# Expert stages: a counter of their own for the second-layer biases, the first normalisation on ScalarE, the softmax between the one-hots

**Profiler page.** How to read it: one execution, slowest core, us unless ns; L and a number is a source line. 1 busy time by engine, 2 the same in 40 slices (tenths; PEclk the granted TensorE clock), 3 DMA queues, 4 the chain that set the end, 5 groups by cost and what they waited for, 6 DMA issues and landing times. The chain is left out here.

```text
span 1761.9 us, 31944 instructions
## 1 busy us (share of the span) xinstructions
PE 1313.2 (75%) x10558; PEld 1071.0 (61%) x10559; DVE 1218.3 (69%) x2086; ACT 804.7 (46%) x1183; POOL 516.5 (29%) x589
## 2 busy tenths in 40 slices
PE   0619999999999164999607999999998359862077
PEld 0308888888888134988505788888887225320066
DVE  3488866665655356976336878878888678798944
ACT  0406633333333042643105565555555036886764
POOL 0014566666663203556302322232222000000000
PEclk9859999999999686999857888888888569996589
DMA  9235732333332444743240000000000100235411
GB/s 326 94 101 170 198 53 48 50 49 52 48 52 32 130 153 130 215 109 49 28 144 13 10 9 12 9 9 9 12 9 1 54 0 1 95 127 207 143 41 56
DMA packets 103398, 134.32 MB, mean 76 GB/s; under 512 B 16144, under 2 KB 87440, under 8 KB 101520
## 3 DMA queue, kind: packets, MB, share of 16 engines
q1 hardware_dynamic: 81808, 103.33, 17.7%
q0 software_dynamic: 21504, 29.83, 10.4%
HBM read 88.43 MB, written 44.70 MB: 76 GB/s over the span
## 5 line engine op out<-in xcount | busy, mean ns | idle before, releaser
L584 ACT ACTIVATE top_x_all<-top_h_ps,top_b1T 128x256 f32<-128x256 f32 x448 | 186.0, 472 | 317.9 <-PE top_h_ps L479 289.2
L477 PE MATMUL top_h_ps<-top_xT_hi,top_w_hi 128*128 128x256 f16 x896 | 246.1, 275 | 1.7 <-DVE top_xT_lo L757 1.7
L478 PE MATMUL top_h_ps<-top_xT_lo,top_w_hi 128*128 128x256 f16 x896 | 246.0, 275 | 0.0
L479 PE MATMUL top_h_ps<-top_xT_hi,top_w_lo 128*128 128x256 f16 x896 | 245.9, 274 | 0.0
L495 PE MATMUL top_y_ps<-top_w_hi,top_x_all 128*128 x896 | 244.2, 273 | 0.3 <-DVE top_x_all L770 0.3
L497 PE MATMUL top_y_ps<-top_w_hi,top_x_all 128*128 x896 | 244.2, 273 | 0.0
L496 PE MATMUL top_y_ps<-top_w_lo,top_x_all 128*128 x896 | 244.2, 273 | 0.0
L357 POOL DMA_INDIRECT x_sum<-top_x_all,top_rows_out x112 | 187.7, 1676 | 115.3 <-POOL top_rows_out L353 82.4
L768 DVE CAST top_x_all<-top_x_all 128x512 f16<-128x512 f32 x224 | 102.1, 456 | 143.7 <-ACT top_x_all L584 129.8
L770 DVE TENSOR_TENSOR top_x_all<-top_x_all 128x512 f16<-128x512 f32 x224 | 155.2, 693 | 7.7
L342 POOL COPY top_rows_in<-top_row_of_slot 128x1 int32<-128x1 int32 (+1 forms) x112 | 97.7, 872 | 181.2 <-DVE top_row_of_slot L747 181.0
(11 more groups left out here) (289 smaller groups left out, 3116.8 us busy)
## 6 DMA issues: line engine op xcount, KB each, us to landing
top_staged<-in_L_xattn_W SPq DMA_DIRECT2D x32, 512.0 KB
top_staged<-in_L_ffn_w SPq DMA_DIRECT2D x32, 512.0 KB
up_raw<-ffn_u_all SPq DMA_DIRECT2D x48, 256.0 KB, 2.1
ffn_yT<-up_raw SPq DMA_DIRECT2D x12, 1024.0 KB, 4.8
normed<-top_x_all SPq DMA_DIRECT2D x2, 4096.0 KB, 14.1
top_w_lo<-in_ctx SPq DMA_DIRECT2D x4, 1024.0 KB, 9.6
top_x_all<-in_x SPq DMA_DIRECT2D x4, 1024.0 KB, 11.9
x_sum<-top_x_all SPq DMA_DIRECT2D x4, 1024.0 KB, 11.1
```

What stands on the lines that cost most here:

```text
L477: nc.tensor.matmul(out, hi, xT_hi[p][:, c, :], start=(c == 0), stop=False)
L478: nc.tensor.matmul(out, hi, xT_lo[p][:, c, :], start=False, stop=False)
L479: last = nc.tensor.matmul(out, lo, xT_hi[p][:, c, :], start=False, stop=(c == DC - 1))
L584: last = nc.scalar.activation(h32[:, fc * R:(fc + 1) * R], h_ps[:, b, q * R:(q + 1) * R], ACT.Relu, bias=b1T[:, bass.ds(e * FC + fc, 1)], ...
```

**Starting point.**

| what | us |
|---|---|
| median of 3 executions | 1765.71 (1765.3 to 1768.78) |
| profiled execution, its own time | 1763.8 |
| profiled execution, span | 1761.9 |
| busy: TensorE matmuls / VectorE / ScalarE / GpSimd | 1313.2 / 1218.3 / 804.7 / 516.5 |
| first stage: last of GpSimd's constants, begin and length | 9.91, 0.19 |
| first stage: first and second quarter of x reach VectorE | 20.49, 23.51 |
| first stage: statistics of one quarter (8 tiles); mean and variance of all 32 | 2.71; 2.22 |
| first stage: `b2` issued | 35.45 |
| `normed` stored: issued, median time to landing | 79.70, 14.1 |
| ScalarE: 4 weight chunks of 128x1024 | 3.88 |
| ScalarE: two 128x256 activations in the steady pipeline | 0.84 |

**Task.**

```
x = x + L0_xattn(layernorm(x), ctx, ...)
    # logits = ctx @ Wg + bg; the 2 best of 8 experts, softmax over those two
    # sum over both of  weight * (relu(xn @ W1[e] + b1[e]) @ W2[e] + b2[e])
x = x + L0_ffn(layernorm(x), ...)
    # gates = softmax(xn @ wg); the best of 8 experts, with a capacity of 512 tokens each
    # weight * (relu(xn @ w1[e] + b1[e]) @ w2[e] + b2[e])
...
layernorm(x) = (x - mean) / sqrt(var + 1e-5)
```

**Modification.** The load of `b2` counts on a semaphore of its own, which VectorE waits for before it routes; TensorE's first wait no longer includes it (in both stages). In the first stage ScalarE takes the square root after all gate copies, and normalises as x * rstd + shift, 8 tiles before the exponential and 24 after; the shift is one more small VectorE operation. ScalarE's first weight split moves behind that. VectorE's softmax of the two weights moves from before the slot computation to between the two sets of one-hots.

```diff
-            sp.dma_start(b2_all[:].rearrange("p e d -> p (e d)"), broadcast_rows(b2, P, E * D)).then_inc(s_small, 16)
+            sp.dma_start(b2_all[:].rearrange("p e d -> p (e d)"), broadcast_rows(b2, P, E * D)).then_inc(s_b2, 16)
...
-            pe.wait_ge(s_small, 48 + 16 * (bg is not None))
+            pe.wait_ge(s_small, 32 + 16 * (bg is not None))
...
-                if g == (6 if gate_source is not None else 3):
+                if gate_source is None and g == 3:
                     act.wait_ge(s_var, 1)
                     nc.scalar.activation(rstd[:], rtmp[:], ACT.Sqrt).then_inc(s_root, 1)
             logits_copy(GROUPS - 1)
-            split_hi(act, 0)
+
+            def normalise(first_tile, end):
+                for t in range(first_tile, end):
+                    mm = nc.scalar.activation(x_all[:, t, :], x_all[:, t, :], ACT.Identity, bias=shift[:, t:t + 1], scale=rstd[:, t:t + 1])
+                return mm
+
+            if gate_source is not None:
+                act.wait_ge(s_var, 1)
+                nc.scalar.activation(rstd[:], rtmp[:], ACT.Sqrt).then_inc(s_root, 1)
+                act.wait_ge(s_scales, 1)
+                act.wait_ge(s_begun, 80)
+                normalise(0, T // 4)
+            else:
+                split_hi(act, 0)
             act.wait_ge(s_diff, 1)
             if choices == 2:
                 nc.scalar.activation(weight[1][:], rtmp[:], ACT.Exp).then_inc(s_exp, 1)
+                normalise(T // 4, T).then_inc(s_normed, 1)
+                split_hi(act, 0)
...
             if gate_source is not None:
-                dve.wait_ge(s_begun, 80)
-            for t in range(T):
...
+                V.scalar_tensor_tensor(shift[:], mean_var[:, :, 0], -1.0, rstd[:], ALU.mult, ALU.mult).then_inc(s_scales, 1)
+            else:
+                for t in range(T):
...
             dve.wait_ge(s_const, 10)
+            dve.wait_ge(s_b2, 16)
             dve.wait_ge(s_lt, GROUPS)
...
                 V.nop().then_inc(s_diff, 1)
-                dve.wait_ge(s_exp, 1)
-                order(V.tensor_scalar(weight[0][:], weight[1][:], 1.0, None, ALU.add))
...
-                V.tensor_tensor(by_token[:], by_token[:], work, ALU.add).then_inc(s_wts, 1)
...
             for c in range(choices):
+                if c == 1:
+                    softmax_of_two()
                 order.tick(V.tensor_tensor(pick_lane[c], lanes(P), by_lane(slot_mod[c][:], P), ALU.is_equal))
```

More of the change, by code:

```diff
@@ L197, in experts @@
         by_token = sb("by_token", [P, T, E], F32)
+        shift = sb("shift", [P, T], F32)
         stats = sb("stats", [P, T, 6], F32)
@@ L233, in experts @@
         y_ps = [pb(f"y_ps{p}", [P, 512], F32) for p in range(2)]
-        s_x = [sem(f"x_quarter{q}_loaded") for q in range(4)]; s_small = sem("small_loaded"); s_gate_in = [sem(f"gate_quarter{q}_loaded") for q in range(4)]
+        s_x = [sem(f"x_quarter{q}_loaded") for q in range(4)]; s_small = sem("small_loaded"); s_b2 = sem("b2_loaded"); s_gate_in = [sem(f"gate_quarter{q}_loaded") for q in range(4)]
         s_staged = [sem(f"staged{c}_loaded") for c in range(CPE)]
@@ L238, in experts @@
         s_const = sem("constants"); s_pool = sem("pool_order"); s_dve = sem("dve_order"); s_act = sem("act_order")
-        s_var = sem("variances"); s_root = sem("roots"); s_normed = sem("normed"); s_stored = sem("normed_stored"); s_begun = sem("x_sum_begun")
+        s_var = sem("variances"); s_root = sem("roots"); s_normed = sem("normed"); s_scales = sem("norm_scales"); s_stored = sem("normed_stored"); s_begun = sem("x_sum_begun")
         s_go = sem("pool_goes_on")
@@ L631, in _ @@
             if gate_source is not None:
-                dve.wait_ge(s_begun, 80)
-            for t in range(T):
[L634 to L639, removed]
+                V.scalar_tensor_tensor(shift[:], mean_var[:, :, 0], -1.0, rstd[:], ALU.mult, ALU.mult).then_inc(s_scales, 1)
+            else:
+                for t in range(T):
+                    if t % GC == 0:
+                        dve.wait_ge(s_tr, t // GC + 1)
+                    order.tick(V.tensor_scalar(x_all[:, t, :], x_all[:, t, :], mean_var[:, t, 0:1], rstd[:, t:t + 1],
+                                               ALU.subtract, ALU.mult))
+                order.wait()
+                V.nop().then_inc(s_normed, 1)
             def by_expert(ap):
@@ L727, in lanes, with softmax_of_two @@
                 return lane_no[:, 0:n].unsqueeze(1).to_broadcast([P, T, n])
+            def softmax_of_two():
+                dve.wait_ge(s_exp, 1)
+                order(V.tensor_scalar(weight[0][:], weight[1][:], 1.0, None, ALU.add))
+                order(V.reciprocal(weight[0][:], weight[0][:]))
+                order(V.tensor_tensor(weight[1][:], weight[1][:], weight[0][:], ALU.mult))
+                order(V.tensor_tensor(by_token[:], onehot[0], by_expert(weight[0][:]), ALU.mult))
+                order(V.tensor_tensor(work, onehot[1], by_expert(weight[1][:]), ALU.mult))
+                V.tensor_tensor(by_token[:], by_token[:], work, ALU.add).then_inc(s_wts, 1)
             for c in range(choices):
+                if c == 1:
+                    softmax_of_two()
                 order.tick(V.tensor_tensor(pick_lane[c], lanes(P), by_lane(slot_mod[c][:], P), ALU.is_equal))
```

**Estimate beforehand.** The prediction took waits, not a full engine, to bound each expert stage's opening. It summed 1765.7 - 35.7 (first stage) - 12.9 (second stage) = 1717.1 us, predicting 1717 us, 8 times in 10 between 1709 and 1729.

**Effect.** Run time went down by 2.8%.

The changed kernel takes 1718.98 us (median of 4 executions, 1716.5 to 1722.83), the kernel before 1767.24 us beside it (4 executions, 1765.3 to 1769.01). The ratio is 0.972, with an interval from 0.9694 to 0.9745: 48.3 us less. The forecast was 1717 us, with a range from 1709 to 1729.

The account below looks back on a forecast made before the run.

Parts of the forecast that it names:

- First stage, forecast 35.7 us less: First expert stage's opening: TensorE starts at about 10 us, gate chain ends about 39, routing moves from 79.84 to 44.1 us.
- Moving the normalising to ScalarE: First expert stage: 32 tiles at 0.3 to 0.42 us each, ending near 60; store lands near 75, before tables at 85.
- The softmax, forecast to change only its place: Softmax operations on VectorE, about 2.1 us, only change places.
- Second stage, forecast 12.9 us less: Second expert stage's opening: TensorE starts near 606.5 with x's first quarter; normalising ends near 633, gate chain near 636.
- the slow outcome: First stage's tiles and gate chain both slow: both gains go, about 1772 us; chance of slower 0.02.
- its two conditions: ScalarE's tiles take three times the estimate, storing rows after the tables; early gate chain mostly at half clock, ending near 65.

**Why the prediction was right.**

**The main cause.** TensorE's wait for the second-layer biases held the openings of both expert stages. In the first stage TensorE's first instruction waited until 44.07 us for a load that it doesn't use, because that load shared a counter with the ones that it does; with a counter of its own it starts at 10.14. The kernel before with only this counter changed came to 1727.79 us beside 1762.87 (ratio 0.9805, 0.9766 to 0.9845), 35.1 us less by the medians, and its trace shows 27.7 us gained in the first opening and 12.5 in the second, 40.1 of the whole change's 47.8. The changed kernel with only this wait put back took 1760.68 us, ratio 0.9983 (0.9962 to 1.0005) to the kernel before: nearly all of the gain was gone. A rule fits to this: the Trainium skill, "DMA: Bandwidth & Descriptors", section "Rules for kernel authors", advises to issue a transfer early and wait for its semaphore late, and to dedicate one semaphore; this trace agrees as to the late wait, with the 33.9 us by which the first instruction moved.

**First stage, forecast 35.7 us less, measured 35.25.** The step was that the gate products (TensorE's chain of transposes and multiplications by the gate's weights), unchanged in length, start at about 10 us and end at about 39, that square root, scales and shift end by 42, and that routing then waits only for the biases at 44.1. The trace has 10.14, 38.79, 41.37 and 44.49. The gate products took 28.65 us instead of 28.81. TensorE's clock, which could have undone that, is recorded at the same level in both; these are the stretches of the gate products in the kernel before and in the changed one (columns: stretch, its length, busy time and count of each engine, granted clock, DMA share, GB/s):

```profile
44.00:73.00 29.00, 27.45 (x129) 13.36 (x129) 4.92 (x17) 15.09 (x20) 0.00 (x0) 1.00 0.15 55
```

```profile
10.00:39.00 29.00, 27.29 (x129) 13.34 (x129) 13.24 (x65) 13.77 (x18) 0.09 (x1) 1.00 1.10 363
```

The granted clock is 1.00, that is 2.4 GHz, in both, although the early stretch runs beside transfers of 363 GB/s instead of 55 and beside 13.24 us of VectorE's statistics. None of it slowed the gate products. The record may not tell all: the first 16 transposes took 3.67 us before and 3.49 after, against 1.09 for 8 later ones, and in the second stage, where the recorded clock is 0.50 at that point (1.2 GHz), they took 3.65. The slow start is the same in both kernels, so it cost the change nothing.

**Moving the normalising to ScalarE: right that it is part of the first stage's gain, and mis-sized in its own duration.** The forecast let it run beside the routing and end near 60 us, at an estimated 0.3 to 0.42 us a tile. It took 11.89 / 24 = 0.495 us a tile and ended at 63.84. The upper end is half of the 0.84 us of two activations in the steady pipeline; those have a constant scale and a bias from a tile, and read the memory of TensorE's results (PSUM). The ones here read both scale and bias from a tile, and x from the working memory (SBUF). No row stands behind the lower end, 0.3. The Trainium skill, "ScalarE: Activation LUTs", section "What ACT_TABLE_LOAD costs", states 186 ns plus 0.833 ns an element, 93 ns more for each operand read per partition, and 93 ns of overlap between neighbours; for 256 elements with both operands that is an estimate of 492 ns, and the trace agrees with 495. No run here separates the operands from the other source. The size did not matter here: the stored rows land near 78 us and the tables come at 85.47. What the move itself is worth depends on the counter. With TensorE's wait put back it gains 4.2 us, since the later square root eats 6.2 of the 10.4 us that VectorE saves; on top of the counter it gains 7.6 us (tables at 93.05 with the counter alone, 85.47 with all), since VectorE would otherwise wait until 41.5 us for x to be copied out and normalise for 10.4 us while the biases are there. The two parts together give 3.3 us more than 27.7 + 4.2. Each of these figures rests on one trace, and the same first opening came at 85.47 and 86.44 us in two traces, so they hold to about 1 us.

**The softmax, forecast to change only its place.** Put back ahead of the slots, it left the kernel at 1718.92 us where the kernel before took 1762.87, and 40.88 us from routing to tables instead of 40.98. That was right, by the trace.

**Second stage, forecast 12.9 us less, measured 12.59.** The mechanism was right: TensorE now follows the first quarter of x and not the biases, and the first transpose moved from 19.63 to 6.62 us behind the stage's begin (GpSimd's first constant), by 13.0 us. That the sum came so close is in part luck. The forecast took the gate products' 28.8 us from the first stage and put TensorE's start before at 620.2 by subtracting them; the trace has the first instruction at 618.40 and the first transpose at 619.54, and from there the products took 29.4 us, where the first stage's took 28.5 from their first transpose (44.34 to 72.88). The 0.8 us between lie in the first multiplication by the gate's weights, 2.72 us instead of 1.89: TensorE's recorded clock was 0.50 (1.2 GHz) when the chain began, behind a wait of 38.88 us, a mean of 0.70 from 623.10 to 626.00, and 1.00 (2.4 GHz) from there on. And by the forecast's own numbers the moved chain ends at 606.5 + 28.8 = 635.3, 13.7 us earlier; its 636 and 12.9 hold 0.8 us that it doesn't account for, which made up for the start set 0.7 us too late. With the wait put back in this stage alone the opening grew from 36.51 to 48.78 us. The one surprise in it, a later last quarter of x, is told at the end.

**The sum.** 1765.7 - 35.7 - 12.9 = 1717.1 was forecast, 1718.98 measured, and the two openings gave 47.8 of the forecast 48.6 us. For the slow outcome that the forecast named, 1772 us, it gives no sum; neither of its two conditions came about. Outside the two openings nothing was forecast to move, and nothing did beyond scatter.

**What to carry to other kernels.**

A counter that collects several loads makes a reader that waits for the full count wait for the last of them: where an engine's first instruction has waited long, look at which transfer ended that wait and whether the instruction reads it. To price such a wait, shift the chain behind it to its real operands and follow it until it meets the next wait; here that was the same load again, at another engine, 3.11 us of it. Work taken off the engine that ends a chain is worth only what the next wait leaves: moving 10.4 us of normalising off VectorE brought 4.2 us with the old wait in place and 7.6 without it.

Still open is what an earlier load of the biases would bring in the first stage, where logits and scales are ready 3.11 us before them; it was not tried.

**What was not expected of the hardware.**

In the second stage the statistics of the last quarter of x began later whenever TensorE started early. VectorE's wait before them was 1.26 us in the changed kernel, 1.59 in the kernel before with the biases' own counter alone, and 1.61 in the changed kernel with the softmax put back; it was 0.29 in the kernel before and in the changed one with TensorE's wait for the biases back in both stages, and 0.28 with that wait back in the second stage alone. The waits between the other quarters differ by less than half a us. Three against three is a clear pattern, but no run here separates its cause; the first stage, where the gate reads another tensor, shows nothing of it (a wait of 0.17 us in both). In the changed kernel it delayed the square root, for whose input ScalarE waited 1.05 us, and with it one gate copy on ScalarE, for which TensorE waited 0.43 us; the gate products of the second stage took 29.8 us from their first transpose (571.74 to 601.50) instead of 29.4 (619.54 to 648.90).
